# Later ScalarE copies of projection pieces, spread z pieces and a later dt*u in a Mamba stage

## The diff under test

ScalarE copies each u piece two steps after the piece is begun rather than one. TensorE makes the four z pieces in three steps (one, two, one) and behind the sums of the step, and ScalarE copies each one step later than TensorE makes it. SiLU of z goes to t = 19 and 20 (before: 18 and 19). dt*u is one step later. The marks T_SILU, T_XPROJ and T_DT keep their values, and so do the steps that hold decays back (`behind`: t = 18, 19 and 29) and the step whose decays all come behind the pieces (`late`: t = 19).

```diff
         T_SILU = T_Z + 2
-        T_XPROJ = T_SILU + 2
+        T_SILU_Z = T_Z + 4
+        T_XPROJ = T_Z + 4
 ...
-                if t in (T_Z, T_Z + 1):
-                    found += [("z", n + 1, 2 * (t - T_Z) + g) for g in range(2)]
+                if T_Z <= t < T_Z + 3:
+                    found += [("z", n + 1, k) for k in ((0,), (1, 2), (3,))[t - T_Z]]
 ...
-                for p in pieces[0:1]:
+                ahead = 1 if pieces and pieces[0][0] != "z" else 0
+                for p in pieces[0:ahead]:
                     make(*p)
                 if q >= SUM_LAG:
                     for g in range(2):
                         sum_states(q - SUM_LAG, g)
-                for p in pieces[1:]:
+                for p in pieces[ahead:]:
                     make(*p)
 ...
-                    if t in (T_U + 1, T_U + 3, T_U + 5, T_U + 7):
-                        u_out(n + 1, (t - T_U) // 2)
-                    if t in (T_Z, T_Z + 1):
-                        for g in range(2):
-                            z_out(n + 1, 2 * (t - T_Z) + g)
+                    if t in (T_U + 2, T_U + 4, T_U + 6, T_U + 8):
+                        u_out(n + 1, (t - T_U) // 2 - 1)
+                    if T_Z + 1 <= t < T_Z + 4:
+                        for k in ((0,), (1, 2), (3,))[t - T_Z - 1]:
+                            z_out(n + 1, k)
                     if t in (T_XPROJ, T_XPROJ + 1):
                         x_out(n + 1, t - T_XPROJ)
                     if t in (T_SILU, T_SILU + 1):
                         silu_u(n + 1, t - T_SILU)
-                    if t in (T_SILU + 1, T_SILU + 2):
-                        silu_z(n + 1, t - T_SILU - 1)
+                    if t in (T_SILU_Z, T_SILU_Z + 1):
+                        silu_z(n + 1, t - T_SILU_Z)
 ...
-                    if k == 8:
+                    if k == 9:
                         step_input(m, h)
```

## What the kernel has to compute

```python
def _mamba(x, inW, cw, cb, xpW, dtW, dtb, Alog, Dp, outW):
    u, z = jnp.split(x @ inW.T, 2, axis=-1)
    u = silu(causal_conv(u, cw) + cb)
    dtr, Bm, Cm = jnp.split(u @ xpW.T, [R, R + S], axis=-1)
    dt = softplus(dtr @ dtW.T + dtb)
    A = -jnp.exp(Alog)
    # over time: h = exp(dt*A) * h + (dt*u) * B;  y = sum over the 16 states of h * C
    y = (ys + u * Dp) * silu(z)
    return y @ outW.T
```

## Where the time went without the edit

| | us |
|---|---|
| median of 3 runs (lowest, highest) | 12158.88 (12155.58, 12161.87) |
| profiled execution, its span | 12162.64, 12160.6 |
| VectorE busy / ScalarE / TensorE | 9545.6 / 7575.7 / 9467.9 |
| VectorE idle ahead of the slot multiply (line 1662) | 174.7, of it 174.5 for ScalarE's slot copy |
| ScalarE idle ahead of its copies of u (line 1386) | 268.6, for TensorE |
| ScalarE idle ahead of its copies of z (line 1391) | 165.7, for TensorE |
| ScalarE idle ahead of the slot copy (line 1460) | 1329.3, of it 1326.5 for VectorE's scan |
| one slot multiply, one scan | 1.213, 2.286 |
| one slot copy, one decay, one u copy, one SiLU of z | 1.022, 1.139, 0.598, 1.043 |

### Its profile

One profiled execution on the slowest core, in us unless ns is written; L12 is line 12 of the kernel. 1 busy time (PEld: TensorE's weight loads), 2 busy tenths in 40 slices (PEclk: granted clock), 3 DMA queues, 4 the chain that ended last, 5 costly groups with the idle time before them and its releaser, 6 DMA issues. The chain is left out here.

```text
span 12160.6 us, 101544 instructions
## 1 busy us (share of the span) xinstructions
PE 9467.9 (78%) x29371; PEld 4724.5 (39%) x29371; DVE 9545.6 (78%) x10609; ACT 7575.7 (62%) x9119; POOL 5843.1 (48%) x2671
## 2 busy tenths in 40 slices
PE   4444589987878878877877877778878877877999
PEld 3322357753333323333333333333333333334776
DVE  7766842219999999999999999999999999995222
ACT  1222233337777777777777777777777777774333
POOL 0000000007677677677677677677677677672000
PEclk7666689999989998999988989998998999988999
DMA  1000000007777777787777777787777777773000
GB/s 51 0 0 0 0 0 0 0 12 271 264 273 257 264 270 260 265 271 264 262 268 263 266 266 266 266 268 265 264 265 266 264 270 262 267 270 109 0 0 14
DMA packets 690914, 2237.67 MB, mean 184 GB/s; under 512 B 106361, under 2 KB 150586, under 8 KB 690538
## 3 DMA queue, kind: packets, MB, share of 16 engines
q1 hardware_dynamic: 690538, 2233.44, 54.5%
HBM read 2216.37 MB, written 16.78 MB: 184 GB/s over the span
## 5 line engine op out<-in xcount | busy, mean ns | idle before, releaser
L1545 POOL TENSOR_TENSOR arena<-arena 128x1024 f32<-128x1024 f32 x2048 | 5063.0, 2475 | 2348.6 <-DVE arena L1672 1882.6
L1334 PE MATMUL psum<-arena,ident 128*128 128x512 f32 x8192 | 4464.3, 671 | 1216.8 <-POOL arena L1545 1209.5
L1672 DVE TENSOR_TENSOR_SCAN arena<-arena,psum 128x1024 f32<-128x1024 f32 x2048 | 4681.7, 2286 | 264.5 <-DVE psum L1662 10.7
L1334 PEld LDWEIGHTS psum<-arena,ident 128*128 128x128 f32 x8192 | 1589.9, 208 | 3754.1 <-POOL arena L1545 2172.3
L1460 ACT ACTIVATE psum<-arena 128x1024 f32<-128x1024 f32 x2048 | 2091.6, 1022 | 1329.3 <-DVE arena L1672 1326.5
L1662 DVE TENSOR_TENSOR psum<-arena,psum 128x1024 f32<-128x1024 f32 x2048 | 2483.7, 1213 | 174.7 <-ACT psum L1460 174.5
L1453 ACT ACTIVATE arena<-arena,m_col 128x1024 f32<-128x1024 f32 x2048 | 2326.1, 1139 | 4.5 <-POOL arena L1571 2.2
L884 ACT ACTIVATE arena<-psum,b 128x512 f32<-128x512 f32 x1024 | 700.9, 687 | 1110.2 <-PE psum L830 1107.8
L1553 POOL TENSOR_TENSOR arena<-arena,minus_one 128x8 f32<-128x8 f32 x88 | 17.9, 204 | 2819.2 <-DVE arena L1642 2819.2
L792 DVE SCALAR_TENSOR_TENSOR arena<-psum,route,arena 128x128 f32<-128x128 f32 x1024 | 286.8, 344 | 1153.3 <-PE psum L840 1146.8
L840 PEld LDWEIGHTS psum<-arena 128*128 128x128 f32 x8192 | 985.8, 198 | 164.2 <-issue 105.3
(11 more groups left out here) (197 smaller groups left out, 8414.5 us busy)
## 6 DMA issues: line engine op xcount, KB each, us to landing
arena<-bc_rows SPq DMA_DIRECT2D x4096, 512.0 KB, 5.1
arena<-tap_rows SPq DMA_DIRECT2D x64, 512.0 KB, 5.3
bc_rows<-arena SPq DMA_DIRECT2D x64, 128.0 KB, 1.9
arena<-in_L_attn_fw_in_W_dram SPq DMA_DIRECT2D x36, 128.0 KB, 6.0
arena<-in_L_attn_bw_in_W_dram SPq DMA_DIRECT2D x36, 128.0 KB, 5.9
x<-in_L_attn_x_dram SPq DMA_DIRECT2D x8, 512.0 KB, 7.2
arena<-in_L_ffn_w_dram SPq DMA_DIRECT2D x2, 2048.0 KB, 8.9
tap_rows<-arena SPq DMA_DIRECT2D x8, 512.0 KB, 3.2
```

The source lines that it names most:

```text
L1334: last = nc.tensor.matmul(y_bank[:, cols[g]], ident[:, :], prod[:, q % BUFS, cols[g]], start=False, stop=(s == STATE - 1))
L1545: pool.tensor_tensor(prod[:, q % BUFS, :], state[:, q % BUFS, :], c_all[:, q % C_BUFS, :], ALU.mult).then_inc(multiplied, 1)
L1672: nc.vector.tensor_tensor_scan(state[:, q % BUFS, along], decay[:, along], driven[:, along], 0.0, ALU.mult, ALU.add).then_inc(scanned, 1)
```

## A guess before measuring

The prediction took VectorE as the limit of the selective-scan stage, waiting on ScalarE's late slot copies. Scan 22 starting 5.4 us later in each of 63 units gave 340 us more: 12500 us, 8 in 10 between 12370 and 12600.

## Timing with the edit

Change in run time: +2.0%.

The changed kernel takes 12402.22 us (12400.32 to 12411.97, four runs) against 12157.23 us (12150.95 to 12161.87, four runs): ratio 1.0203, 95% interval 1.0186 to 1.0221. That is 245 us slower. The profiled execution has a span of 12402.2 us, 241.6 more than before, and the Mamba stage holds all of it.

A forecast was written before the change was run, and what follows sets the result against it.

The forecast's parts named there:

- VectorE limits, and it pays what ScalarE is late: Selective-scan stage: VectorE is the limit, waiting mainly on ScalarE's late B copies; 5.4 us more a unit, 340 us in all.
- Step 17's wait vanishes: VectorE's 0.65 us wait at step 17 goes, since the z copies ScalarE waited for in steps 15 and 16 are removed.
- the strongest counter-case: Early ScalarE at step 18 absorbs late z piece and loads; only step 17's 0.65 us won, 12118 us; faster: chance 0.05.
- The late z piece: Fourth z matmul stands behind the half's first sum; its copy in step 18 comes late and ScalarE idles some 5 us.
- The two extra table loads: Step 20 on ScalarE: exponential, last SiLU, another exponential; two more table loads of 1.28 us each.
- dt*u priced at nothing: Moving dt*u shifts one VectorE instruction by a step, changes no total and is priced at nothing.

## Review

### Why the prediction held, and which step of it was wrong

The main cause of the 245 us is two delays of ScalarE, each undone alone and both together. The fourth z matmul stood behind a sum of TensorE that cannot begin before VectorE's gate, which left ScalarE idle for 3.6 us a unit in the mean at the head of its busiest stretch; put ahead of that sum, the kernel went from 12402.22 to 12184.85 us. And a decay's exponential was put between the two SiLUs of z, two more table loads in each of 63 units; with both SiLUs in one step the kernel took 12202.82 us. With both undone it took 12012.20 us, faster than the 12159.44 us that the kernel before took beside these runs. So the two delays cost 390.0 us, and the rest of the change gained 147.2: 74.0 from the later dt*u, measured alone, and 73.3 from the later copies and the spread z pieces. That leaves 242.8 against the 12159.44 us.

- **VectorE limits, and it pays what ScalarE is late.** Right. From laying ScalarE's instructions end to end in one unit, 5.4 us a unit or 340 us had been forecast for the slots up to step 22. VectorE's waits for ScalarE's slot copies in steps 17 to 22, added up over the trace, went from 132.1 to 453.2 us, 321.1 more or 5.1 a unit. The forecast named slots 21 and 22; the waits are 73.5 us for slot 20, 149.9 for 21 and 229.8 for 22.
- **Step 17's wait vanishes.** Right in all 63 units: 46.3 us before, none after. It is the gain the strongest counter-case rested on, and it was small beside what followed.
- **The late z piece.** Right, though shorter than forecast: ScalarE was to idle some 5 us and idled 4.3 or a little more in 36 units and some 2.65 in 27. The forecast took the sum ahead of the piece with 5.2 us from one unit. It takes 5.2 us in the 36, at a granted clock of 0.67 for TensorE, and 3.5 in the 27, at 1.00. Undone alone it was worth 217.4 us.
- **The two extra table loads.** Right: 1283 ns each, and they are on VectorE's path. With the z piece in time, undoing them was worth 172.7 us, or 172.7 / 126 = 1.37 us a load (the edit also puts the second SiLU a step earlier). That is the listed 1.28 and about 0.1 us of overlap that a load breaks: without one between them, ScalarE's next instruction starts 0.10 us before the listed end of the one ahead (a SiLU of u at 6159.57 is listed with 1.14 us, the next instruction starts at 6160.61), and behind a load it does not. The Trainium skill, page "ScalarE: Activation LUTs", section "Table sets: the hidden batching unit", says to batch activations by set, and the trace agrees with that rule; the page's section "What ACT_TABLE_LOAD costs" has the same 1283 ns but about 2.66 us for a whole switch, and here the measured 1.37 us decides.
- **dt*u priced at nothing: wrong.** The prediction said that the move shifts one instruction by a step and changes no total. Moved alone it made the kernel 74.0 us faster (12159.44 to 12085.45). In its old place dt*u began while GpSimd's product was running and took 2023 ns in the mean; one step later it begins ahead of the product and takes 1202. In the changed kernel this saves 105.2 us, and 39.1 go back to longer waits for slot copies in steps 9 and 30, right behind it. The 66 us left are most of the 98 us by which the forecast of 12500 us was too high. Another 27 are shorter waits for the output projection, which the prediction left out, and 19 are the 321.1 in place of 340; the 15 us estimated below go the other way.

The 241.6 us between the two profiled spans add up so: 360.9 more of waits for slot copies in all steps, 105.2 less of dt*u, and VectorE's waits for the output projection down from 50.4 to 23.1 us. That is 228.4. An estimate for the rest: a multiply that waited loses the overlap with the scan ahead of it (a scan is listed with 2.29 us, but an unhindered multiply starts 2.20 us behind its start) and the scan behind it starts 0.02 us later, about 0.11 us; there are 136 more such waits, 15 us. Why the output projection's wait shrank was not tested.

### What to carry to other kernels

When a copy is given more slack by moving it, follow the thing that feeds it too: a piece that moves behind work which itself waits for another engine can end up later than its new consumer. Read an engine's instruction order for function changes, not for counts: the same two SiLUs cost two loads more as soon as one exponential stands between them. And an instruction's place can change its duration, as dt*u's did from 2023 to 1202 ns, so compare its mean time with its shortest before pricing a move at nothing.

### What the runs showed of the hardware

Here a VectorE multiply with both inputs in SBUF and a GpSimd multiply did not run side by side. The one that began second was listed longer, by about what was left of the first: dt*u 1.97 us when it began inside a product, 1.20 when it began first, and the product that began behind dt*u 3.20 us instead of 2.36. The slot multiply, with one input in PSUM, takes 1213 ns in the mean in step with the same products. The Trainium skill, page "SBUF — State Buffer", section "Who interferes with whom", says that a VectorE instruction with two SBUF inputs contends with a GpSimd instruction that reads SBUF, and that the order of issue decides who blocks; this trace agrees, with the numbers above. GpSimd was held up in both places, 3.35 us in the mean for the product behind dt*u before and 3.20 after; what the move took away is VectorE's 0.82 us, which was on the path.

TensorE's granted clock was not the same in each unit of one execution. In the changed kernel TensorE took 3.5 us from the first sum of the half to the start of the fourth z matmul in 27 units, at a granted clock of 1.00 (2.4 GHz), and 5.2 us in 36, at 0.67 in the mean. In one of the 36 it had idled 2.09 us for VectorE's gate, began the sum at 1.00, fell to 0.50 (1.2 GHz) in the middle of it and was back at 1.00 before its end; in one of the 27 it had idled 2.09 us as well and stayed at 1.00. Why is not shown.
